# K/V projection in three fp32r passes instead of fp32, and the output projection two units late instead of three

**Trace summary.** How to read it: one execution, slowest core, us unless ns; L and a number is a source line. 1 busy time by engine, 2 the same in 40 slices (tenths; PEclk the granted TensorE clock), 3 DMA queues, 4 the chain that set the end, 5 groups by cost and what they waited for, 6 DMA issues and landing times.

```text
span 162.5 us, 2594 instructions; the slowest of 8 cores (160.3 to 162.5 us)
## 1 busy us (share of the span) xinstructions
PE 152.5 (94%) x726; PEld 111.3 (69%) x726; DVE 97.8 (60%) x320; ACT 98.7 (61%) x344; POOL 79.4 (49%) x81
## 2 busy tenths in 40 slices
PE   7989969985999999999999999999999999999992
PEld 7734435563956875785687688688768967687781
DVE  0366156245299369739927863993697598356551
ACT  3125042127876977877797686769668876973130
POOL 1012030035433984695396469439745953986100
PEclk9975899999999999999999999999999999999999
DMA  5999990009975294657719365662800330000001
GB/s 151 199 304 334 332 333 10 4 5 255 260 258 177 81 271 144 234 143 244 226 48 301 114 222 145 242 183 81 262 0 0 113 149 0 0 0 2 4 0 65
DMA packets 5102, 23.96 MB, mean 147 GB/s; under 512 B 576, under 2 KB 960, under 8 KB 3040
## 3 DMA queue, kind: packets, MB, share of 16 engines
q1 hardware_dynamic: 4752, 23.33, 46.2%
q10 hardware_dynamic: 336, 0.46, 1.1%
HBM read 23.53 MB, written 0.26 MB: 146 GB/s over the span
## 4 chain that ended last, share of the span: by engine, by line
PE 87%; ACT 6%; DVE 2%; issue 2%; POOL 1%; DVEq 0%; ACTq 0%; POOLq 0%
PE bank L309 16%; PE bank L324 16%; PE bank L259 6%; PE bank L420 5%; PE bank L273 5%; PE bank L390 4%; PE bank L345 4%; PE bank L453 4%; PE bank L449 4%; PE bank L347 4%; PE bank L280 2%; PE bank L372 2%; PE bank L475 2%; PE bank L397 2%; PE bank L250 1%
## 5 line engine op out<-in xcount | busy, mean ns | idle before, releaser
L940 POOL TENSOR_TENSOR wo_lo<-wo_raw,wo_hi 128x512 fp32r<-128x512 f32 x32 | 43.2, 1362 | 3.8 <-ACT wo_hi L498 3.6
L324 PE MATMUL bank<-wkv_raw,xT 128*128 128x256 f32 x128 | 30.2, 380 | 1.4 <-DVE rs_k L775 1.4
L309 PE MATMUL bank<-wq_raw,xT 128*128 128x512 f32 x64 | 30.2, 594 | 0.0
L324 PEld LDWEIGHTS bank<-wkv_raw,xT 128*128 128x128 f32 x128 | 23.7, 190 | 4.9 <-DVE rs_k L775 1.6
L918 POOL TENSOR_TENSOR rc_q<-rc_q,rs_q 128x512 f32<-128x512 f32 x8 | 10.2, 1271 | 30.2 <-DVE rs_q L757 30.2
L836 DVE CUSTOM_DVE_ANT_0 sc<-bank,cst 128x128 f32<-128x128 f32 x32 | 7.5, 288 | 21.3 <-PE bank L390 21.2
L498 ACT ACTIVATE wo_hi<-wo_raw 128x512 fp32r<-128x512 f32 x32 | 19.8, 625 | 0.0
L633 ACT ACTIVATE sc<-sc,scmin 128x128 f32<-128x128 f32 x32 | 12.4, 390 | 7.0 <-DVE scmin L836 7.0
L309 PEld LDWEIGHTS bank<-wq_raw,xT 128*128 128x128 f32 x64 | 10.9, 190 | 7.9 <-issue 7.6
L345 PE MATMUL bank<-wo_hi,o_r 128*128 128x512 f32 x32 | 15.5, 485 | 0.0
L546 ACT ACTIVATE es_q<-bank,nmax_q 128x128 f32<-128x128 f32 x32 | 11.3, 367 | 4.5 <-DVE rs_q L757 4.5
(11 more groups left out here) (119 smaller groups left out, 310.4 us busy)
## 6 DMA issues: line engine op xcount, KB each, us to landing
wq_raw<-wq_dram SPq DMA_DIRECT2D x8, 1024.0 KB, 5.9
wo_raw<-wo_dram SPq DMA_DIRECT2D x8, 1024.0 KB, 5.9
wkv_raw<-wkv_dram SPq DMA_DIRECT2D x8, 512.0 KB, 6.3
effT<-fwT_dram SPq DMA_DIRECT2D x4, 256.0 KB, 7.3
cst<-consts_dram SPq DMA_DIRECT2D x1, 512.0 KB, 13.3
x<-xs_dram SPq DMA_DIRECT2D x1, 256.0 KB, 3.4
x<-xs_dram ACTq DMA_DIRECT2D x1, 256.0 KB, 8.0
mT<-mag_dram SPq DMA_DIRECT2D x1, 256.0 KB, 8.4
```

What stands on the lines that cost most here:

```text
L309: mm = pe.matmul(q_bank[:, :], xT[:, k, OWN, :], wq_raw[u % QBUF][:, k, :], start=first, stop=last)
L324: mm = pe.matmul(kv_made_in[:, t, :, :], xT[:, k, t, :], wkv_raw[u % 2][:, k, :], start=k == 0, stop=k == KT - 1)
L940: pool.tensor_tensor(wo_lo[g % OBUF][:, h, :], wo_raw[g % 2][:, h, :], wo_hi[g % OBUF][:, h, :].bitcast(F32), ALU.subtract).then_inc(wo_lo ...
```

**Timings so far.**

| what | before |
|---|---|
| median time | 164.72 us |
| time of the profiled execution | 164.67 us |
| its span on the slowest core | 162.5 us |
| TensorE matmuls busy | 152.5 us (94%) |
| ScalarE / VectorE / GpSimd busy | 98.7 / 97.8 / 79.4 us |
| chain of waits by engine | PE 87%, ACT 6%, DVE 2% |
| K/V projection, matmul instructions (L324) | 128, 30.2 us of the busy time |
| rounding of output weights on ScalarE (L498, 128x512) | 32, mean 625 ns |
| K/V weight load (512 KB), Q and output weight loads (1,024 KB) | 6.3 us, 5.9 us to landing |
| turns of the rotated Q (L372), units 0 to 7, in the chain | 40.93, 54.99, 68.94, 82.90, 97.46, 112.02, 126.58, 139.80 us |

**Computes.**

```python
x = x + 0.5 * ffn(layernorm(x))          # x: (4, 256, 512); W plus a LoRA term, columns normalised
x = x + attention(layernorm(x))
x = x + 0.5 * ffn(layernorm(x))

# attention: 32 query heads, 8 K/V heads, D = 128
q, k, v = h @ Wq, h @ Wk, h @ Wv         # h: (256, 512)
g = k                                    # the K projection is also the gate
o_lin = gla_scan(softmax(q), softmax(k), v, log_sigmoid(g) / 16)
y = sliding_window_attn(rope(q), rope(k), v)       # window 64
o = bf16(0.5 * y + 0.5 * o_lin) @ Wo
```

**Change tried.** ScalarE rounds the K/V weights to fp32r (`wkv_hi`) and the normalised input to fp32r (`xT_hi`), and VectorE subtracts to get the rests (`wkv_lo`, `xT_lo`). The projection adds hi·hi, hi·lo and lo·hi, each a matmul in fp32r. The K/V weight load now waits for the rest of two units before and not for its projection. The output projection runs two units late, and its steps in the last unit shift.

```diff
-LAG = 3
+LAG = 2
 # SyncE, load_wkv(g)
-                    sp.wait_ge(kv_made, g - 1)
+                    sp.wait_ge(wkv_lo_made, g - 1)
 # TensorE, project_kv(u, tiles)
-                pe.wait_ge(wkv_in[u % 2], 16 * (u // 2 + 1))
+                pe.wait_ge(wkv_hi_made, u + 1)
+                pe.wait_ge(wkv_lo_made, u + 1)
...
-                        mm = pe.matmul(kv_made_in[:, t, :, :], xT[:, k, t, :], wkv_raw[u % 2][:, k, :],
-                                       start=k == 0, stop=k == KT - 1)
+                        acc, x_hi, w_hi = kv_made_in[:, t, :, :], xT_hi[:, k, t, :], wkv_hi[u % 2][:, k, :]
+                        pe.matmul(acc, x_hi, w_hi, start=k == 0, stop=False)
+                        pe.matmul(acc, x_hi, wkv_lo[u % 2][:, k, :], start=False, stop=False)
+                        mm = pe.matmul(acc, xT_lo[:, k, t, :], w_hi, start=False, stop=k == KT - 1)
 # TensorE, the last unit
-                    output(u - 3, range(0, 2))
+                    output(u - 2, range(0, 2))
...
-                    output(u - 3, range(2, GRP))
-                    output(u - 2, range(0, 2))
+                    output(u - 2, range(2, GRP))
+                    output(u - 1, range(0, 1))
...
-                    output(u - 2, range(2, 3))
+                    output(u - 1, range(1, 2))
...
-                    output(u - 2, range(3, GRP))
-                    output(u - 1, range(0, 2))
+                    output(u - 1, range(2, GRP - 1))
...
-            output(UNITS - 2, range(2, GRP))
+            output(UNITS - 2, range(GRP - 1, GRP))
+            keep_warm(3, kv_bank)
 # ScalarE
+            def round_wkv(g):
+                act.wait_ge(wkv_in[g % 2], 16 * (g // 2 + 1))
+                if g >= 2:
+                    act.wait_ge(kv_made, g - 1)
+                act.activation(wkv_hi[g % 2][:, :, :], wkv_raw[g % 2][:, :, :], ACT.Copy).then_inc(wkv_hi_made, 1)
...
+            round_wkv(2)
             for u in range(UNITS):
...
                 split_wo(u, 1)
+                if u + 3 < UNITS:
+                    round_wkv(u + 3)
 
                 act.wait_ge(masked, u + 1)
 # VectorE
+            def rest_wkv(g):
+
+                dve.wait_ge(wkv_hi_made, g + 1)
+                dve.tensor_tensor(wkv_lo[g % 2][:, :, :], wkv_raw[g % 2][:, :, :], wkv_hi[g % 2][:, :, :].bitcast(F32),
+                                  ALU.subtract).then_inc(wkv_lo_made, 1)
...
                 copy_kr(u)
+                if u + 2 < UNITS:
+                    rest_wkv(u + 2)
                 dve.wait_ge(scored, u + 1)
```

More of the change, by code:

```diff
@@ L94, in layer_program @@
         xT = sb("xT", [P, KT, HALVES, P])
+        xT_hi = sb("xT_hi", [P, KT, HALVES, P], F32R)
+        xT_lo = sb("xT_lo", [P, KT, HALVES, P], F32R)
         stat = sb("stat", [P, HALVES, 6])
@@ L100, in layer_program @@
         wkv_raw = [sb(f"wkv_raw{i}", [P, KT, 2 * D]) for i in range(2)]
+        wkv_hi = [sb(f"wkv_hi{i}", [P, KT, 2 * D], F32R) for i in range(2)]
+        wkv_lo = [sb(f"wkv_lo{i}", [P, KT, 2 * D], F32R) for i in range(2)]
         wo_raw = [sb(f"wo_raw{i}", [P, GRP, HID]) for i in range(2)]
@@ L161, in layer_program @@
         x_in, wq_in, wkv_in, wo_in = sems("x_in"), sems("wq_in", QBUF), sems("wkv_in"), sems("wo_in")
+        wkv_hi_made, wkv_lo_made = sem("wkv_hi_made"), sem("wkv_lo_made")
+        xT_hi_made, xT_lo_made = sem("xT_hi_made"), sem("xT_lo_made")
         wo_hi_made, wo_lo_made = sem("wo_hi_made"), sem("wo_lo_made")
@@ L318, in project_kv @@
                     pe.wait_ge(vmix_made, u)
-                pe.wait_ge(wkv_in[u % 2], 16 * (u // 2 + 1))
+                pe.wait_ge(wkv_hi_made, u + 1)
+                pe.wait_ge(wkv_lo_made, u + 1)
                 for t in tiles:
                     if u == 0:
-                        pe.wait_ge(xT_made[1], tile_count(1, t))
+                        pe.wait_ge(xT_lo_made, tile_count(1, t))
                     for k in range(KT):
-                        mm = pe.matmul(kv_made_in[:, t, :, :], xT[:, k, t, :], wkv_raw[u % 2][:, k, :],
-                                       start=k == 0, stop=k == KT - 1)
+                        acc, x_hi, w_hi = kv_made_in[:, t, :, :], xT_hi[:, k, t, :], wkv_hi[u % 2][:, k, :]
+                        pe.matmul(acc, x_hi, w_hi, start=k == 0, stop=False)
+                        pe.matmul(acc, x_hi, wkv_lo[u % 2][:, k, :], start=False, stop=False)
+                        mm = pe.matmul(acc, xT_lo[:, k, t, :], w_hi, start=False, stop=k == KT - 1)
                 if tiles[-1] == PAST:
@@ L483, in copy_norm @@
                 turned = norm_bank[t][:, :].rearrange("p (k t) -> p k t", k=KT)
-                act.activation(xT[:, :, t, :], turned, ACT.Copy).then_inc(xT_made[r], 1)
+                if r == 0 or t == OWN:
+                    act.activation(xT[:, :, t, :], turned, ACT.Copy).then_inc(xT_made[r], 1)
+                if r == 1:
+                    act.activation(xT_hi[:, :, t, :], turned, ACT.Copy).then_inc(xT_hi_made, 1)
+            def round_wkv(g):
[3 more added lines that the diff above has]
+                act.activation(wkv_hi[g % 2][:, :, :], wkv_raw[g % 2][:, :, :], ACT.Copy).then_inc(wkv_hi_made, 1)
             def copy_norm_halves():
@@ L523, in _ @@
             copy_norm(0, PAST)
+            round_wkv(0)
             find_rstd(1, OWN)
@@ L527, in _ @@
             copy_norm(1, PAST)
+            round_wkv(1)
             def copy_kv(u):
@@ L708, in add_ffn_past, with rest_xT @@
                 dve.tensor_tensor(x[:, PAST, :], y, x[:, PAST, :], ALU.add).then_inc(ffn_added, 1)
+            def rest_xT(t):
+                n = tile_count(1, t)
+                dve.wait_ge(xT_hi_made, n)
+                dve.tensor_tensor(xT_lo[:, :, t, :], norm_bank[t][:, :].rearrange("p (k t) -> p k t", k=KT),
+                                  xT_hi[:, :, t, :].bitcast(F32), ALU.subtract).then_inc(xT_lo_made, 1)
+            def rest_wkv(g):
+                dve.wait_ge(wkv_hi_made, g + 1)
+                dve.tensor_tensor(wkv_lo[g % 2][:, :, :], wkv_raw[g % 2][:, :, :], wkv_hi[g % 2][:, :, :].bitcast(F32),
+                                  ALU.subtract).then_inc(wkv_lo_made, 1)
             def make_eff(k):
@@ L734, in _ @@
             normalise(1, PAST)
+            rest_xT(OWN)
+            rest_wkv(0)
+            rest_xT(PAST)
             def q_in():
@@ L812, in _ @@
             rotate_q(0)
+            rest_wkv(1)
             prepare_k(0)
```

**Forecast.** The prediction took TensorE, busy 94% of the span, to bound the kernel. It summed 164.7 + 10.5 (waits) + 0.5 (first units) - 2 (saving kept) = 173.7 us, range 167.5 to 178.5 us.

**After the run.** The kernel now needs 11.3% more time.

The kernel takes 183.24 us (median of 4 executions, 182.26 to 184.59), against 164.64 us before (median of 4, 164.48 to 164.73): 18.6 us slower, a ratio of 1.113 (95% interval 1.103 to 1.123). Medians here are over all executions, while the ratios leave out those in which one die ran over 1% longer than the other at a lower granted clock. In the profiled execution the slowest core is core 7 with a span of 180.7 us, against 162.5 us.

The account below looks back on a forecast made before the run.

Parts of the forecast that it names:

- this wait: ScalarE, units 1 to 4: rounding unit u + 3's K/V weights before the exponentials waits for their load; about 10.5 us.
- the size of one wait: Units 1 to 4: exponentials start 4.7 us late, 2.1 us are slack, some 2.6 us reach the mix.
- The slack behind the exponentials: Between the exponentials' end at 103.3 us and VectorE's mix at 105.4 us: 2.1 us of slack.
- The landing on the slowest core: K/V load in the unit shown: queued behind 1 MB of output weights, issued at 98.33 us, it lands at 105 us.
- The saving that was to stay, 2 us in units 5 and 6 and at the end: TensorE's quicker K/V projection: 5 us in all, hidden in units 1 to 4; about 2 us kept.
- as quick as forecast: TensorE's K/V projection: 0.12 us per fp32r pass over 256 columns, twelve in about 1.4 us, 0.3 us less per tile.
- the first units 0.5 us later: Start of the kernel: preparing the first units adds about 0.5 us.
- up to 1.9 us from the outputs two units late: Last unit: four output steps move to an earlier unit with idle time, worth up to 1.9 us.
- The rival way: K/V weights land in time or ScalarE's wait is absorbed; 5 us and part of 1.9 us come; about 159 us; faster 0.10.

**Why the prediction was wrong in its size.**

The forecast was 173.7 us, slower than before, with a range to 178.5 us. The kernel took 183.24 us against 164.64 us. The direction and the mechanism held; the loss came out twice as large.

**The main cause.** In units 1 to 4 ScalarE, which runs its instructions in order, waits for the K/V weights of three units ahead before it may compute the score exponentials of the present unit. The load of these weights is issued behind the output-weight load, which is itself released by GpSimd's last step of the unit before. On the slowest core ScalarE stood idle for such loads 22.9 us in all, 1.4 us of it in unit 0. With the load issued one unit earlier and everything else of the change kept, the kernel took 164.9 us, the time of the kernel before (ratio 1.002, 0.998 to 1.007). With only this wait for the load put into the kernel before, and none of the new work, it took 181.0 us (178.0 to 183.6). The forecast named this wait, its place, its units and the order of the loads, and all of that held.

**The step that failed: the size of one wait.** The forecast put 2.6 us on each of four units, 10.5 us in all. On the slowest core they cost 5.6, 4.9, 5.0 and 2.6 us, 18.2 us in all. Two terms were off. The forecast moved the exponentials by 4 x 4.7 = 18.8 us, measured from the issue of the output weights; the slowest core had 21.8 us. It let 4 x 2.1 = 8.4 us of that vanish in slack; 4.1 us did. The other 0.4 us came in the later steps.

- *The slack behind the exponentials.* The forecast read 2.1 us between their end (103.3 us) and VectorE's mix (105.4 us) as slack. Half of it wasn't: only 1.0 us a unit was. VectorE's reciprocal of the sums stands ahead of its clearing and masking of the linear scores, so these wait for the exponentials too; in the kernel after, the mix starts 1.1 us behind them, with VectorE busy almost all that time. The cores with the shortest waits show this term without the other: on core 5 the load landed sooner than forecast (5.8 to 6.0 us behind its issue, 6.1 to 6.4 us behind that of the output weights, where 6.7 us were forecast), and the four units still grew by 3.1, 3.1, 2.9 and 2.8 us.
- *The landing on the slowest core.* The time is that of the slowest core, and there the K/V load needed 8.3, 7.5, 7.0 and 5.9 us, where the median of before was 6.3 us. The difference to core 5 explains the first two units fully: 19.60 - 17.07 = 2.5 us of period against 8.30 - 5.78 = 2.5 us from issue to rounding, and 18.82 - 17.06 = 1.8 us against 7.54 - 5.76 = 1.8 us. The third has 1.2 us of landing in 2.2 us; the remaining 1.0 us is TensorE at the lower clock, 0.66 from 105 to 110 us: its output steps started 0.43 us apart and not 0.23 us, and VectorE waited 0.89 us for them ahead of the next rotation of Q. Keeping TensorE busy in the waits brought the clock back in two of the three units looked at and the time from 183.2 to 181.9 us, inside the uncertainty. Why the load is slower on some cores is open. In unit 1, cores 1 and 5 issued it first and had it in 5.7 and 5.8 us; the six others issued it 1.0 to 2.3 us later and had it in 6.9 to 8.3 us. In unit 4 the issues of the eight cores lay 8 us apart, and all had it in 5.8 to 6.2 us. This would fit contention between cores, but no run tested that.

**The saving that was to stay, 2 us in units 5 and 6 and at the end.** It did not come. The passes were as quick as forecast, 0.12 us each and 1.44 us for twelve against 1.73 us before. But VectorE's subtraction of the weight rest runs beside GpSimd's scaling of the Q exponentials, which went from 1.03 to 2.02 us, and TensorE waits for that. With the early load and the subtraction left out of the loop the kernel took 163.05 us, 0.988 of before (0.983 to 0.992); with it, 164.9 us. The forecast never priced the subtraction. VectorE had been idle where it was put: 2.8 us ahead of its first step on the scores in unit 4. The Trainium skill, "SBUF — State Buffer", section on the two separate sides, says that a VectorE instruction with two SBUF inputs and a GpSimd instruction that reads SBUF exclude each other for a whole instruction on a shared pair of ports. The trace agrees: the subtraction ran from 97.52 to 99.45 us, and GpSimd's scaling, released at 98.32 us, ended at 100.34 us, about 0.9 us behind the end of the subtraction. The subtraction itself took 1.93 us there, beside a rest that GpSimd was still making, and 1.21 us where it was shortest in that run.

**The smaller terms.** The forecast had the first units 0.5 us later; on the slowest core unit 1's rotation of Q came 0.5 us earlier. But the eight cores lie 2.3 us apart there, as they did before (2.0 us), so neither sign is shown. It had up to 1.9 us from the outputs two units late. That part alone took 165.56 us, 1.002 of before (0.998 to 1.006): the stretch behind the last rotation of Q got 0.5 us shorter, and two earlier units, where the forecast saw idle time for these steps, grew by 0.3 us each.

**The rival way,** that the weights land in time and the kernel gets to 159 us, did not happen. Even with the load issued early enough it stayed at 164.9 us.

**What to carry to other kernels.**

When an in-order engine gets a wait for a load, follow the load back through its queue to what releases the load ahead of it; if that hangs on the same engine's later work, the wait closes a ring, and every turn of it holds the full landing time, on the core where that is longest. Before calling a gap slack, check whether the operations that fill it stand behind the late one in program order. And an idle slot of VectorE may not be free if GpSimd works in it: look at the length of GpSimd's instructions there.

**What the runs showed of the hardware that was not expected.**

- A pair of loads (1 MB and 512 KB, issued 0.37 us apart) landed 5.7 and 5.8 us behind the second issue on cores 1 and 5, and 8.3 us behind it on core 7, in unit 1 of the same execution.
- On core 7, idle times of TensorE of 4.7, 3.5 and 2.5 us were followed by a granted clock of 0.62, 0.71 and 0.66; on core 5, 2.2 us were followed by 1.00. The Trainium skill, "TensorE: Matmul & The Clock Gate", Part 1 on the clock gate, gives two levels, 1.2 and 2.4 GHz; a mean of 0.62 over 4.5 us is a stretch mostly at the lower one.
- An fp32r matmul with 256 columns and its own weight load starts every 0.12 us, where 512 columns take 0.23 us. The weight load is shown with 0.19 to 0.20 us, more than the distance of two starts, so that length isn't its pace.
